# Taking the groups with long neighbour lists first in a four-layer graph network, and testing the lists later

## The diff under test

The connected groups of the first layer are taken in a new order: group 22 spreads its six levels over the first six places (with groups 0 to 4 in the first five of them), group 21 its three over the next three (with 5 and 6), then groups with two levels and with one alternate, and the rest follow. A group that spreads its levels keeps one of the two neighbour buffers until its own place. A place's first levels are asked for ahead of its own rows, the further levels behind them. The stores go to the group's own columns. The test of the lists moves from step 26 to three steps after the last connected unit, step 32.

```diff
+def neighbours_order(n_levels):
+    by_level = {n: [c for c, m in enumerate(n_levels) if m == n] for n in set(n_levels)}
+    ones, twos = by_level[1], by_level[2]
+    order, buffer, asked = [], {}, {}
+    for c in sorted((c for c, n in enumerate(n_levels) if n > 2), key=lambda c: -n_levels[c]):
+        for k in range(n_levels[c]):
+            asked.setdefault(len(order), []).append((c, k))
+            one = ones.pop(0) if k + 1 < n_levels[c] else c
+            if one != c:
+                asked[len(order)].insert(0, (one, 0))
+            buffer[one] = int(one == c)
+            order.append(one)
+    while ones or twos:
+        for these in (twos, ones):
+            if these:
+                c = these.pop(0)
+                buffer[c] = 1 - buffer[order[-1]]
+                asked[len(order)] = [(c, k) for k in range(n_levels[c])]
+                order.append(c)
+    return order, buffer, asked
...
-                        landed(e.dma_start(xs_dram[:, g * NB:(g + 1) * NB, :], xg[b][:]), f"xs_out{b}")
+                        landed(e.dma_start(xs_dram[:, columns(g), :], xg[b][:]), f"xs_out{b}")
...
+                    def ask_neighbours(c, k):
+                        b = n_buffer[c]
+                        if k > 0:
+                            at_least(e, f"n_in{b}", n_count[c, k - 1])
+                        elif n_last[c] is not None:
+                            at_least(e, "acc", n_last[c] + 1)
+                        for j in range(NB):
+                            col = c * NB + j - (R - CAPS[k])
+                            ix = by_index(nbr[k][:, col:col + 1])
+                            if k == 0:
+                                landed(e.indirect_dma_start(ng[b][:, j, :], None, x_in, ix), f"n_in{b}")
+                            else:
+                                landed(e.indirect_dma_start(ng[b][:, j, :], None, x_in, ix, compute_op=ALU.add), f"n_in{b}")
...
-                        for j in range(g * NB, (g + 1) * NB):
+                        if g == ISO:
+                            at_least(e, "nbr", LEV)
+                        asked = n_asked[g - ISO] if g >= ISO else []
+                        for c, k in asked:
+                            if k == 0:
+                                ask_neighbours(c, k)
+                        for j in range(columns(g).start, columns(g).stop):
                             landed(e.indirect_dma_start(xg[b][:, j % NB, :], None, x_in, by_index(perm[:, j:j + 1])),
                                    f"x_in{b}")
-                        if g >= ISO:
-                            c = g - ISO
-                            before = 128 * sum(n_levels[c % 2:c:2])
...
+                        for c, k in asked:
+                            if k > 0:
+                                ask_neighbours(c, k)
...
-                    def add_neighbours(c):
-                        g = ISO + c
+                    def add_neighbours(q):
+                        g, c = ISO + q, order[q]
+                        b = n_buffer[c]
                         at_least(e, f"x_in{g % XB}", 128 * (g // XB + 1))
-                        at_least(e, f"n_in{c % 2}", 128 * sum(n_levels[c % 2:c + 1:2]))
-                        if c >= 2:
+                        at_least(e, f"n_in{b}", n_count[c, n_levels[c] - 1])
+                        if q >= 2:
                             at_least(e, "turned", 4 * (g - 2) + 4)
...
-            CHECK = 26
+            CHECK = con[0, 11].s + 3
```

More of the change, by code:

```diff
@@ L221, in fast_path, with columns @@
     n_levels = [levels(c) for c in range(CON)]
+    order, n_buffer, n_asked = neighbours_order(n_levels)
+    n_count, n_last, n_total, last = {}, {}, [0, 0], [None, None]
+    for q in range(CON):
+        for c, k in n_asked[q]:
+            b = n_buffer[c]
+            if k == 0:
+                n_last[c], last[b] = last[b], order.index(c)
+            n_total[b] += 16 * NB
+            n_count[c, k] = n_total[b]
+    def columns(g):
+        c = g if g < ISO else ISO + order[g - ISO]
+        return slice(c * NB, (c + 1) * NB)
     def dram(name, *shape, dt=F32):
@@ L408, in _ @@
                             at_least(e, "z", 4 * g)
-                            landed(e.dma_start(h_dram[:, (g - 1) * NB:g * NB, :], z[(g - 1) % 2][:]),
+                            landed(e.dma_start(h_dram[:, columns(g - 1), :], z[(g - 1) % 2][:]),
                                    f"h_out{(g - 1) % 2}")
                     at_least(e, "z", 4 * G)
-                    landed(e.dma_start(h_dram[:, (G - 1) * NB:, :], z[(G - 1) % 2][:]), f"h_out{(G - 1) % 2}")
+                    landed(e.dma_start(h_dram[:, columns(G - 1), :], z[(G - 1) % 2][:]), f"h_out{(G - 1) % 2}")
                     for b in range(XB):
@@ L446, in _ @@
                                 at_least(e, "acc", g - XB - ISO + 1)
-                        for j in range(g * NB, (g + 1) * NB):
+                        if g == ISO:
+                            at_least(e, "nbr", LEV)
+                        asked = n_asked[g - ISO] if g >= ISO else []
+                        for c, k in asked:
+                            if k == 0:
+                                ask_neighbours(c, k)
+                        for j in range(columns(g).start, columns(g).stop):
                             landed(e.indirect_dma_start(xg[b][:, j % NB, :], None, x_in, by_index(perm[:, j:j + 1])),
                                    f"x_in{b}")
-                        if g >= ISO:
-                            c = g - ISO
-                            before = 128 * sum(n_levels[c % 2:c:2])
-                            if c == 0:
-                                at_least(e, "nbr", LEV)
-                            if c >= 2:
[L456 to L468, removed]
+                        for c, k in asked:
+                            if k > 0:
+                                ask_neighbours(c, k)
                         if g >= MINE_FROM and n_mine < R:
@@ L753, in sum_squares @@
                         e.sem_inc(sem("sum_sq"), 1)
-                    def add_neighbours(c):
-                        g = ISO + c
+                    def add_neighbours(q):
+                        g, c = ISO + q, order[q]
+                        b = n_buffer[c]
                         at_least(e, f"x_in{g % XB}", 128 * (g // XB + 1))
-                        at_least(e, f"n_in{c % 2}", 128 * sum(n_levels[c % 2:c + 1:2]))
-                        if c >= 2:
+                        at_least(e, f"n_in{b}", n_count[c, n_levels[c] - 1])
+                        if q >= 2:
                             at_least(e, "turned", 4 * (g - 2) + 4)
-                        done(stt(out=flat(acc[c % 2][:]), in0=flat(xg[g % XB][:]), scalar=fac[:, 0:1],
-                                 in1=flat(ng[c % 2][:]), op0=ALU.mult, op1=ALU.add), "acc")
+                        done(stt(out=flat(acc[q % 2][:]), in0=flat(xg[g % XB][:]), scalar=fac[:, 0:1],
+                                 in1=flat(ng[b][:]), op0=ALU.mult, op1=ALU.add), "acc")
                     for g in range(3):
@@ L918, in fast_path @@
         for b in range(2):
-            goes_on[f"got_in{XB + b}"] = f"n_in{b}", 128 * sum(n_levels[b::2])
+            goes_on[f"got_in{XB + b}"] = f"n_in{b}", n_total[b]
         goes_on["got_in5"] = "mine_in", 16 * R
```

## What the kernel has to compute

```python
# GIN: sum over the neighbours, two matmuls, batch norm over all nodes
neigh = jax.ops.segment_sum(node_feats[src], dst, num_segments=n)
h = (1.0 + eps) * node_feats + neigh
h = jax.nn.relu(h @ W1 + b1) @ W2 + b2
mean = jnp.mean(h, axis=0)
var = jnp.mean(jnp.square(h - mean), axis=0)
h = (h - mean) * jax.lax.rsqrt(var + BN_EPS) * gamma + beta
...
x = _layernorm(x + _L0_gnn_ref(x, src, dst, ...), axis=-1)
# then three layers of graph attention, each: x = _layernorm(x + layer(x))
```

## Where the time went without the edit

| what | us |
|---|---|
| time, median of 3 runs | 5134.42 (5133.43 to 5135.31) |
| the profiled execution's own time | 5137.13 |
| its span | 5135.3 |
| busy: TensorE, VectorE, ScalarE, GpSimd | 3590.0, 3208.8, 2412.2, 3180.9 |
| TensorE busy in the 512 us from 512 to 1024 (2461 matmuls, 144 to a group) | 503.5 |
| TensorE busy in the 60 us from 1540 to 1600 | 0.0 |
| VectorE busy in the 100 us from 1950 to 2050 | 0.0 |
| VectorE from the end of the test to the last connected unit's statistics (2071.5 to 2130.5) | 59.0 |

### Profiler output for the unedited kernel

One profiled execution on the slowest core, in us unless ns is written; L12 is line 12 of the kernel. 1 busy time (PEld: TensorE's weight loads), 2 busy tenths in 40 slices (PEclk: granted clock), 3 DMA queues, 4 the chain that ended last, 5 costly groups with the idle time before them and its releaser, 6 DMA issues.

```text
span 5135.3 us, 54264 instructions
## 1 busy us (share of the span) xinstructions
PE 3590.0 (70%) x18056; PEld 2975.8 (58%) x18056; DVE 3208.8 (62%) x5976; ACT 2412.2 (47%) x5027; POOL 3180.9 (62%) x2666
## 2 busy tenths in 40 slices
PE   5999999999963691768568766768755777243352
PEld 4888888888852571546456654656544656232241
DVE  5876523333311880677597587795866896945864
ACT  1333333333321571568467655566553566542443
POOL 3236776556774887078485484883555635876877
PEclk9999999999986896889789878889887888666676
DMA  4332335444542893466473686687694676555452
GB/s 116 115 112 96 113 109 147 146 146 139 140 119 51 303 304 81 143 175 190 94 209 131 160 325 169 181 304 186 232 257 143 194 271 145 186 180 103 159 149 107
DMA packets 293698, 850.93 MB, mean 166 GB/s; under 512 B 61472, under 2 KB 171206, under 8 KB 238886
## 3 DMA queue, kind: packets, MB, share of 16 engines
q1 hardware_dynamic: 158278, 550.97, 29.1%
q0 software_dynamic: 129088, 292.36, 26.2%
q10 hardware_dynamic: 6048, 4.07, 0.3%
HBM read 520.08 MB, written 327.12 MB: 165 GB/s over the span
## 4 chain that ended last, share of the span: by engine, by line
POOL 22%; DVE 20%; PE 13%; issue 8%; DMA 2%; ACT 2%; SPq 0%; POOLq 0%; ACTq 0%; DVEq 0%
POOL f_got L1076 7%; POOL f_lists_buf L1097 6%; PE f_psum L1441 5%; PE f_psum L1429 5%; POOL out L1087 4%; DVE f_stats L1263 4%; DVE f_got L1222 3%; DVE f_own L1225 3%; POOL out L1091 3%; DVE f_own L1219 2%; POOL f_lists_buf L1076 2%; PE f_psum L1418 1%; DVE f_own L1252 1%; DVE f_own L1250 1%; DMA f_got<-fast_rows,f_pos 1%
## 5 line engine op out<-in xcount | busy, mean ns | idle before, releaser
L1076 POOL DMA_INDIRECT f_got<-fast_rows,f_pos x936 | 1141.3, 1219 | 639.9 <-issue 281.5
L1429 PE MATMUL f_psum<-f_WG,f_xTs 128*128 128x264 f32 x2944 | 818.5, 411 | 358.4 <-ACT f_xTs L1366 305.3
L1441 PE MATMUL f_psum<-f_WG,f_xTs 128*128 128x256 f32 x2496 | 683.9, 407 | 286.5 <-ACT f_xTs L1366 191.7
L1429 PEld LDWEIGHTS f_psum<-f_WG,f_xTs 128*128 128x128 f32 x2944 | 535.1, 203 | 501.3 <-ACT f_xTs L1366 323.6
L880 PE MATMUL f_psum<-f_xT,f_W 128*128 128x256 f32 x3136 | 717.0, 382 | 1.3 <-ACT f_xT L822 1.3
L890 PE MATMUL f_psum<-f_W,f_hid 128*128 128x256 f32 x3136 | 710.5, 380 | 8.5 <-DVE f_z L739 8.5
L1441 PEld LDWEIGHTS f_psum<-f_WG,f_xTs 128*128 128x128 f32 x2496 | 458.3, 205 | 397.8 <-ACT f_xTs L1366 205.6
L890 PEld LDWEIGHTS f_psum<-f_W,f_hid 128*128 128x128 f32 x3136 | 597.0, 190 | 90.3 <-issue 8.9
L880 PEld LDWEIGHTS f_psum<-f_xT,f_W 128*128 128x128 f32 x3136 | 586.4, 192 | 74.7 <-ACT f_xT L822 1.7
L448 POOL DMA_INDIRECT f_xg<-x,f_perm x392 | 395.3, 1008 | 362.6 <-PE f_psum L871 217.3
L739 DVE COPY f_z<-f_psum 128x512 f32<-128x512 f32 x196 | 134.7, 689 | 727.6 <-PE f_psum L890 723.9
(11 more groups left out here) (250 smaller groups left out, 5924.2 us busy)
## 6 DMA issues: line engine op xcount, KB each, us to landing
f_res<-fast_x SPq DMA_DIRECT2D x118, 1024.0 KB
fast_rows<-f_row SPq DMA_DIRECT2D x92, 1056.0 KB, 5.4
f_own<-fast_rows SPq DMA_DIRECT2D x92, 1056.0 KB, 9.0
fast_x<-f_own SPq DMA_DIRECT2D x69, 1024.0 KB, 5.4
fast_x<-f_xg SPq DMA_DIRECT2D x49, 1024.0 KB, 6.7
fast_h<-f_z SPq DMA_DIRECT2D x49, 1024.0 KB, 4.3
f_iso<-fast_h SPq DMA_DIRECT2D x26, 1024.0 KB, 10.5
f_own<-fast_h SPq DMA_DIRECT2D x23, 1024.0 KB, 9.2
```

The costliest lines, as they stand in the source:

```text
L1076: landed(e.indirect_dma_start(got[n % GOT][:, j, :], None, rows_dram[v.t], by_index(pos[k][:, col:col + 1])), f"got_in{n % GOT}")
L1429: e.matmul(p[:, i * 512:i * 512 + RW], xT[n % 3][:, k, i * P:(i + 1) * P], WG[v.t + 1][:, k, :], start=(k == 0), stop=False)
L1441: e.matmul(p[:, at:at + C], xT[n % 3][:, k, i * P:(i + 1) * P], w, start=(k == 0), stop=False)
```

## A guess before measuring

The prediction took GpSimd's gather issuing to hold up TensorE in the first layer, and the partners' lists to hold up VectorE afterwards. Gains of 90 and about 40 us, together 130, turn 5134 into 5003 us, range 4960 to 5045.

## Timing with the edit

Run time went down by 2.1%.

| | before | after |
|---|---|---|
| time, median of 4 runs, us | 5134.86 (5133.43 to 5137.04) | 5027.94 (5026.89 to 5029.2) |
| ratio | | 0.9787, 95% interval 0.9775 to 0.9799 |
| span of the profiled execution, us | 5135.3 | 5027.4 |
| last matmul of the first layer ends, us | 1657.9 | 1603.7 |
| first gather of rows of the second layer, us | 2173.5 | 2070.7 |

The kernel is 106.9 us faster. The two moments in the table split the gain: the first layer ends 54.2 us sooner, and the first gather comes 102.9 us sooner, so the passage from one layer to the next gave another 48.7 us.

A forecast was written before the change was run, and what follows sets the result against it.

The forecast's parts named there:

- the two terms: First layer: 90 us less TensorE waiting for sums; passage to the second layer: first gather of rows about 40 us sooner.
- I leave 40 us of the 131.0 us; 90 us go: First layer: with levels mixed among one-level groups, TensorE's 131.0 us wait for the last groups' sums shrinks to 40 us.
- beginning two groups ahead: First layer: GpSimd, at 23 to 38 us per group against TensorE's about 30, begins two groups ahead.
- the one free list buffer is refilled only after the sum before: First layer: the long group holds one of two list buffers, so the other waits for the previous sum; no separate size.
- About 40 us sooner: Passage between layers: the second layer's first gather of rows, waiting 118.9 us for rows, comes about 40 us sooner.
- 63 us, less some 20 us: Passage: the later test lets VectorE do some 63 us of work first, while partners' lists land some 20 us later.
- The last connected unit's rows do wait behind the test: Passage: with the test six steps back, the last connected group's rows wait behind it; no separate size.
- The strongest way to slower: First nine groups: single free list buffer makes GpSimd and TensorE alternate, 9 times some 30 us added, 5270 us; slower 0.03.

## Looking back

### Why the direction was right and the sizes of both gains were off

The prediction was 5003 us with a range of 4960 to 5045; measured were 5027.94. The way and the two places were right; of the two terms one was far too large and the other too small.

**The main cause.** The kernel is faster because two waits were filled with work that had been standing elsewhere. In the first layer TensorE stood 131.0 us for the sums of the last groups, while GpSimd had idled 88.3 us earlier, in the one-level groups, for buffers. The new order moves the many-level gathers into that idle time: TensorE's waits are 68.2 us, the layer ends 54.2 us sooner, and with the new order alone the kernel took 5078.3 us against 5133.5. In the passage VectorE stood 121.8 us for the partners' lists; with the test six steps later it stands 79.4 us, the next layer's first gather comes another 48.7 us sooner, and with the later test alone the kernel took 5084.5 us.

**"I leave 40 us of the 131.0 us; 90 us go": this is the step that failed.** The mechanism was right, and GpSimd did become the bound, but 68.2 us stayed. The term was mis-sized because it counted on GpSimd beginning two groups ahead and keeping that lead. The prediction saw that the one free list buffer is refilled only after the sum before, and gave this no price of its own. It cost the lead at once: GpSimd stood 26.9 us before the second place, and from there to 1415 us TensorE waited ten times for a sum, as a place that carries a level of the long group took GpSimd about 39 us to issue (906.6 to 946.0 us) against TensorE's 30. With a third buffer for neighbours' rows that wait was gone, TensorE's waits were 47.3 us, near the 40 of the prediction, and the kernel took 5000.8 us. With only 48 fetches of partners' lists moved behind the last gather, the waits were 38.5 us and the kernel took 4993.8 us. That the bound is GpSimd's issuing and not the landing of gathers is seen in the sums that waited for gathers: they began 1.8 to 5.8 us after the last of them had been issued.

**A smaller piece that was not in the sum.** Waits fell by 62.8 us, but the layer ended only 54.2 us sooner. TensorE's own work on the connected groups became longer: the first of the two large matmuls took 345.6 us instead of 339.1, the transposes 58.0 instead of 56.7. After seven of the ten waits TensorE restarted slowly, before it did so only four times, as the last section shows.

**"About 40 us sooner" for the first gather: 48.7 us.** The first gather of rows into the next layer was to gain what VectorE does ahead of the test, 63 us, less some 20 us by which the partners' lists land later. Both terms held: VectorE's wait is 42.4 us shorter although the lists landed some 22.5 us later in the block, so it did some 65 us more ahead of the test; and the lists are later because GpSimd issues slower beside a busy VectorE (325.8 us for the 232 fetches instead of 307.5). What was undersized is the gain behind the test, some 6 us. The last connected unit's rows do wait behind the test, as forecast, but ScalarE and TensorE work off what is queued while VectorE waits: before, ScalarE took up that unit's norm some 7 us after VectorE had finished its statistics (2130.6 to 2137.6 us); in the kernel after it did so at 1953.4 us, while VectorE was already waiting, and from 1962.0 us until the test was over it stood idle. From the end of the test to the first gather 31 us pass (2039.7 to 2070.7 us); before it was 102 us (2071.3 to 2173.5). No run separates these 6 us; this is read from the traces.

**The strongest way to slower, GpSimd and TensorE taking turns through nine places,** did not come about: GpSimd waited for a sum twice, 29.4 us in all. Once its lead was gone it arrived later than the sums did, so the single buffer no longer held it up.

**Not a gain that is shown.** The spans differ by 5 us more than the first gather moved. But the profiled execution of the kernel before took 5137.1 us, 2 to 4 us above the medians of its two series of runs (5134.86 and 5133.48); and with one half of the change alone the time fell by 55.2 and 49.0 us where the first gather came 55.3 and 49.2 us sooner. Nothing shows that the attention layers gained.

### What to carry to other kernels

Spreading the expensive items over cheap ones helps only as far as the issuing engine has spare time there: add up its issues per place against the pace of the engine it feeds, and first move out what nobody waits for yet. An item that holds one of two buffers over several places takes the double buffering from all the others; the price is the lead of the producer, to be read from the trace as its idle time and not to be assumed kept. And a test that waits for a slow producer belongs behind all the work that doesn't need it, even where that work slows the producer.

### What the runs showed of the hardware

**A gather that adds costs its issuer more.** On GpSimd most adding gathers took 1.53 us to issue, and most plain ones 0.95, both with 0.3 us between two. Beside some VectorE instructions they took longer: the adding gather that GpSimd began at 928.76 us in the kernel after, 0.4 us after VectorE had begun a sum, took 3.38 us.

**A gather's issue takes longer beside a VectorE product of two SBUF operands.** GpSimd's and VectorE's instructions of the kernel before around 1745 us, from the timeline of all engines:

```profile
1741.97 2.71 DVE L1263 BATCH_NORM_STATS2 f_stats<-f_own 128x6 f32<-128x256 f32 x8
...
1743.06 0.94 POOL L1097 DMA_INDIRECT f_lists_buf<-fast_lists,f_nbr  x1 [0.30 <-issue]
...
1744.31 0.95 POOL L1097 DMA_INDIRECT f_lists_buf<-fast_lists,f_nbr  x1 [0.30 <-issue]
...
1745.37 2.29 DVE L1242 TENSOR_TENSOR f_own<-f_own,f_bn_mul 128x2048 f32<-128x2048 f32 x1
...
1745.56 2.92 POOL L1097 DMA_INDIRECT f_lists_buf<-fast_lists,f_nbr  x1 [0.30 <-issue]
...
1747.69 2.29 DVE L1243 TENSOR_TENSOR f_own<-f_own,f_bn_add 128x2048 f32<-128x2048 f32 x1
```

During the statistics, which read one SBUF operand (1742.0 to 1744.7 us), an issue took 0.94 us; the one that began 0.2 us after a product of two SBUF operands had begun took 2.92 us and ended 0.8 us after that product. The Trainium skill's page "SBUF — State Buffer", section "Who interferes with whom", says that a VectorE instruction with two SBUF inputs contends with a GpSimd instruction that reads SBUF. This trace agrees (2.92 us against 0.94), and the gather takes its indices from SBUF; that it is the reading of the indices that was held up is not shown.

**Waits cost clock.** TensorE's timeline of the kernel after at the end of its longest wait for a sum, and its row for two of the stretches (columns as above):

```profile
1017.24 1.12 PE L917 MATMUL f_psum<-f_ident,f_acc 128*128 128x128 f32 x4 [14.43 <-DVE f_acc L807]
1018.14 4.53 PE L926 MATMUL f_psum<-f_xT,f_W 128*128 128x256 f32 x16
...
1025.96 0.60 PE L917 MATMUL f_psum<-f_ident,f_acc 128*128 128x128 f32 x4
1026.40 3.62 PE L926 MATMUL f_psum<-f_xT,f_W 128*128 128x256 f32 x16
```

```profile
1015.00:1019.00 4.00, 1.76 (x7) 1.59 (x8) 3.38 (x3) 0.60 (x1) 3.39 (x3) 0.50 0.31 87
...
1023.00:1027.00 4.00, 4.00 (x22) 3.54 (x21) 0.69 (x1) 1.68 (x5) 2.83 (x3) 1.00 0.33 100
```

After standing 14.4 us TensorE restarted at a granted clock of 0.50, that is 1.2 GHz, and the first four transposes took 1.12 us instead of 0.60, the first sixteen matmuls 4.53 instead of 3.62: about 1.4 us for one wait. Of the ten waits, seven were followed by such a slow start and three were not (3.62 us); the first sixteen matmuls of the seven took 0.9 to 2.4 us longer than 3.62, 11.9 us together. Before, all four waits were followed by one, 6.1 us together. More waits, though shorter, cost 5.7 us more here.
